# Channels as 128 + 64, Gram matrices rearranged by their stores, and the last stage's weights loaded two stages earlier

### Which function is being tuned?

```python
qkv = (x @ qkv_w.T + qkv_b).reshape(Bs, Ns, 3, H, d).transpose(2, 0, 3, 1, 4)   # 12 heads of 16
q, k, v = (qkv[0], qkv[1], qkv[2])
qgr = jnp.linalg.qr(q, mode='reduced')[0]
kgr = jnp.linalg.qr(k, mode='reduced')[0]
dots = jnp.einsum('bhnd,bhmd->bhnm', qgr, kgr)
attn_g = dots * dots * grassman_scale
cat = jnp.concatenate([attn_g, attn_g], axis=1)
mixed = jnp.einsum('oc,bcnm->bonm', conv_w, cat) + conv_b[None, :, None, None]
attn = jax.nn.softmax(mixed, axis=-1)
out = jnp.einsum('bhnm,bhmd->bhnd', attn, v)
...
h = jnp.einsum('bsd,hd->bsh', x, _quant_weight(W1)) + b1      # weights rounded to 8-bit integers x scale
h = _fq(jax.nn.gelu(h, approximate=False), s_gelu, -128.0, 127.0)
y = _fq(jnp.einsum('bsh,dh->bsd', h, _quant_weight(W2)) + b2, s_out, -128.0, 127.0)
```

### What does the change do?

In `qkv` the channels are cut as 128 + 64. The 64 remaining channels of the second token tile are put on partitions 64 to 127, those of the first on 0 to 63, each with its own copy of the weights. The bias leaves the products and is added by VectorE, which evicts all of q, k and v; ScalarE no longer evicts any of q and k. Gram matrices go out by six DMAs an image on GpSimd's queue, which write them as [side, head, 16x16], and `factor` reads each side with one DMA. The weights of `ffn` are loaded in `factor` on ScalarE's queue, and rounded at the start of `attend`.

```diff
+            def store_gram(i, b):
+                g = 2 * i + b
+                pool.wait_ge(gram_out[b], i + 1)
+                pool.sem_inc(pool_fence)
+                for c in range(HG):
+                    at = HD * (c % 2)
+                    pool.dma_start(scratch["gram"][g].rearrange("t h s -> (t h) s")[c::HG].rearrange("r (i d) -> i r d", i=HD),
+                                   gram[b][HD * c:HD * c + HD, :, at:at + HD]).then_inc(gram_stored[b], 16)
...
+            def rest_of(b, t):
+                return normed_t[b][REST * t:REST * t + REST, REST_OF[t]:REST_OF[t] + tiles[t][1]]
             def project_qk(i, b):
                 g = 2 * i + b
                 pe.wait_ge(normed_t_done, g + 1)
+                pe.wait_ge(w_in, 80)
                 for t, rows in tiles:
                     pe.wait_ge(qk_out[t], g)
-                    for c in range(2):
-                        last = nc.tensor.matmul(qk_ps[t][0:rows, 0:2 * D], normed_t[b][0:C + 1 - c, c, T0 * t:T0 * t + rows],
-                                                w[0:C + 1 - c, c, 0:2 * D], start=c == 0, stop=c == 1)
-                    last.then_inc(qk_done[t], 1)
+                    nc.tensor.matmul(qk_ps[t][0:rows, 0:2 * D], normed_t[b][:, T0 * t:T0 * t + rows], w_main[:, 0:2 * D],
+                                     start=True, stop=False)
+                for t, rows in tiles:
+                    nc.tensor.matmul(qk_ps[t][0:rows, 0:2 * D], rest_of(b, t), w_rest[REST * t:REST * t + REST, 0:2 * D],
+                                     start=False, stop=True).then_inc(qk_done[t], 1)
...
-                nc.scalar.activation(normed_t[b][0:C, :, :], norm_ps[0:C, 0:2 * N].rearrange("p (c n) -> p c n", c=2),
-                                     ACT.Copy).then_inc(normed_t_done, 1)
+                nc.scalar.activation(normed_t[b][:, 0:N + T1], norm_ps[:, 0:N + T1], ACT.Copy)
+                nc.scalar.activation(normed_t[b][0:REST, N + T1:2 * N], norm_ps[0:REST, N + T1:2 * N], ACT.Copy)\
+                  .then_inc(normed_t_done, 1)
...
-                nc.vector.tensor_copy(qk[b][0:T1, 1, :], qk_ps[1][0:T1, 0:2 * D]).then_inc(qk_out[1], 1)
+                for t, rows in tiles:
+                    dve.wait_ge(qk_done[t], g + 1)
+                    nc.vector.tensor_tensor(qk[b][0:rows, t, :], qk_ps[t][0:rows, 0:2 * D], bias[0:rows, 0:2 * D],
+                                            ALU.add).then_inc(qk_out[t], 1)
...
-            for h in range(H):
-
-                f = HD * (h % HG)
-                eng.dma_start(gram[part, h, :].rearrange("b (i d) -> b i d", i=HD),
-                              scratch["gram"][:, f:f + HD, 2 * t + h // HG, f % QUAD:f % QUAD + HD]).then_inc(gram_in, 16)
+            eng.dma_start(gram[part], scratch["gram"][:, t]).then_inc(gram_in, 16)
...
             load(act, 1)
+            WEIGHTS = ("w1", "w2", "ident", "b1", "b2", "s_gelu", "s_out")
+            for name in WEIGHTS:
+                act.dma_start(weights[name][:], io[name]).then_inc(weights_in, 16)
...
+            quantise_weights()
             attention_walk(dve, image)
```

More of the change, by code:

```diff
@@ L561, in two @@
             return [make(f"{name}{b}", *a) for b in range(2)]
-        w = sb("w", [C + 1, 2, 3 * D])
+        w_main = sb("w_main", [128, 3 * D])
+        w_rest = sb("w_rest", [128, 3 * D])
+        bias = sb("bias", [128, 3 * D])
         ident = sb("ident", [128, 128])
@@ L571, in qkv @@
         normed = two(sb, "normed", [128, 2, D])
-        normed_t = two(sb, "normed_t", [C + 1, 2, N])
+        normed_t = two(sb, "normed_t", [128, 2 * N])
         qk = two(sb, "qk", [128, 2, 2 * D])
@@ L579, in qkv @@
         qk_ps = two(ps, "qk_ps", [128, 512])
-        v_ps = ps("v_ps", [128, 512])
+        v_ps = two(ps, "v_ps", [128, 512])
         gram_ps = ps("gram_ps", [128, 512])
         turn_ps = ps("turn_ps", [128, 2, 512])
-        w_in, setup, dve_step, fence = sem("w_in"), sem("setup"), sem("dve_step"), sem("fence")
+        w_in, bias_in, setup, dve_step, fence = (sem(n) for n in ("w_in", "bias_in", "setup", "dve_step", "fence"))
+        pool_fence = sem("pool_fence")
         h_in, moments_done, std_done, normed_done, turned = (two(sem, n) for n in (
@@ L594, in qkv @@
         tiles = ((0, T0), (1, T1))
+        REST = D - 128
+        REST_OF = (N + T1, N)
         @block.sync
         def _(sp):
-            sp.dma_start(w[0:C], io["qkv_w"][0:C]).then_inc(w_in, 16)
-            sp.dma_start(w[C:C + 1], io["qkv_w"][C:C + 1]).then_inc(w_in, 16)
-            sp.dma_start(ident[:], io["ident"]).then_inc(w_in, 16)
             def load(i, b):
@@ L607, in load @@
                 sp.dma_start(h[b][NP - T0:T1, 1, :], io["txt"][g]).then_inc(h_in[b], 16)
+            sp.dma_start(ident[:], io["ident"]).then_inc(w_in, 16)
+            sp.dma_start(w_main[0:C], io["qkv_w"][0:C, 0]).then_inc(w_in, 16)
+            sp.dma_start(w_main[C:128], io["qkv_w"][0:128 - C, 1]).then_inc(w_in, 16)
+            for half in (0, REST):
+                sp.dma_start(w_rest[half:half + REST], io["qkv_w"][128 - C:C, 1]).then_inc(w_in, 16)
+            row = io["qkv_w"][C:C + 1, 0]
+            sp.dma_start(bias[:], bass.AP(row.tensor, row.offset, [[0, 128], [1, 3 * D]])).then_inc(bias_in, 16)
             def store_v(i, b):
@@ L635, in _ @@
             for b in range(2):
-                nc.gpsimd.memset(normed_t[b][:], 1.0).then_inc(setup, 1)
                 nc.gpsimd.memset(moments[b][:], 1.0).then_inc(setup, 1)
+            def store_gram(i, b):
[6 more added lines that the diff above has]
+                                   gram[b][HD * c:HD * c + HD, :, at:at + HD]).then_inc(gram_stored[b], 16)
+            in_pairs(pool, B, store_gram)
+            for b in range(2):
+                pool.wait_ge(gram_stored[b], 16 * HG * B // 2)
         @block.tensor
         def _(pe):
-            pe.wait_ge(w_in, 48)
-            pe.wait_ge(setup, 5)
+            pe.wait_ge(w_in, 16)
+            pe.wait_ge(setup, 3)
             def turn_normed(i, b):
@@ L648, in turn_normed @@
                 for t, rows in tiles:
-                    for c in range(2):
-                        last = nc.tensor.transpose(norm_ps[0:C, N * c + T0 * t:N * c + T0 * t + rows],
-                                                   normed[b][0:rows, t, C * c:C * c + C], ident[0:rows, 0:rows])
-                last.then_inc(turned[b], 1)
+                    nc.tensor.transpose(norm_ps[:, T0 * t:T0 * t + rows], normed[b][0:rows, t, 0:128],
+                                        ident[0:rows, 0:rows])
+                nc.tensor.transpose(norm_ps[0:REST, REST_OF[0]:REST_OF[0] + T0], normed[b][:, 0, 128:D], ident[:])
+                nc.tensor.transpose(norm_ps[:, REST_OF[1]:REST_OF[1] + T1], normed[b][0:T1, 1, D - 128:D],
+                                    ident[0:T1, 0:T1]).then_inc(turned[b], 1)
+            def rest_of(b, t):
+                return normed_t[b][REST * t:REST * t + REST, REST_OF[t]:REST_OF[t] + tiles[t][1]]
             def project_qk(i, b):
@@ L666, in project_v @@
                 for t, rows in tiles:
-                    for c in range(2):
-                        last = nc.tensor.matmul(v_ps[0:rows, D * t:D * t + D], normed_t[b][0:C + 1 - c, c, T0 * t:T0 * t + rows],
-                                                w[0:C + 1 - c, c, 2 * D:3 * D], start=c == 0, stop=c == 1)
+                    nc.tensor.matmul(v_ps[t][0:rows, 0:D], normed_t[b][:, T0 * t:T0 * t + rows], w_main[:, 2 * D:3 * D],
+                                     start=True, stop=False)
+                for t, rows in tiles:
+                    last = nc.tensor.matmul(v_ps[t][0:rows, 0:D], rest_of(b, t),
+                                            w_rest[REST * t:REST * t + REST, 2 * D:3 * D], start=False, stop=True)
                 last.then_inc(v_used[b], 1)
@@ L697, in _ @@
         def _(act):
-            act.wait_ge(setup, 5)
+            act.wait_ge(setup, 3)
             def norm(i, b):
@@ L722, in back @@
                                      ACT.Copy).then_inc(qk_t_out[b], 1)
-            staged(act, B, (0, norm), (2, copy_qk), (1, copy_normed), (3, back))
+            staged(act, B, (0, norm), (1, copy_normed), (3, back))
         @block.vector
         def _(dve):
-            dve.wait_ge(setup, 5)
+            dve.wait_ge(setup, 3)
             def statistics(i, b):
@@ L757, in copy_qkv @@
                 g = 2 * i + b
-                dve.wait_ge(qk_done[1], g + 1)
+                dve.wait_ge(bias_in, 16)
                 dve.wait_ge(qk_used[b], i)
-                nc.vector.tensor_copy(qk[b][0:T1, 1, :], qk_ps[1][0:T1, 0:2 * D]).then_inc(qk_out[1], 1)
+                dve.wait_ge(top_stored[b], 16 * i)
+                dve.sem_inc(fence)
+                for t, rows in tiles:
+                    dve.wait_ge(qk_done[t], g + 1)
+                    nc.vector.tensor_tensor(qk[b][0:rows, t, :], qk_ps[t][0:rows, 0:2 * D], bias[0:rows, 0:2 * D],
```

(95 more changed lines are left out.)

49 lines of the change are left out of this document (3 added, 46 removed).

### What did one profiled run look like?

How to read it: one execution, slowest core, us unless ns; L and a number is a source line. 1 busy time by engine, 2 the same in 40 slices (tenths; PEclk the granted TensorE clock), 3 DMA queues, 4 the chain that set the end, 5 groups by cost and what they waited for, 6 DMA issues and landing times. The chain is left out here.

```text
span 3072.6 us, 84868 instructions
## 1 busy us (share of the span) xinstructions
PE 2599.3 (85%) x28296; PEld 1532.7 (50%) x28296; DVE 2292.9 (75%) x4455; ACT 1921.4 (63%) x3844; POOL 1004.4 (33%) x1746
## 2 busy tenths in 40 slices
PE   7888888679999102999999999999999994777786
PEld 3444433357777101555555555555555552445454
DVE  7999999944444593577777777777777774888887
ACT  5656566433333001678888888888888872777776
POOL 0000000000000502567677777776777660000000
PEclk9888889889999655699999999999999996999998
DMA  2222222134444603477778777877787761122221
GB/s 72 62 63 67 63 68 63 49 104 131 131 131 129 73 0 95 122 167 174 169 172 179 172 171 171 179 173 170 171 179 171 172 160 51 54 77 69 69 84 62
DMA packets 342597, 356.28 MB, mean 116 GB/s; under 512 B 191212, under 2 KB 274253, under 8 KB 342415
## 3 DMA queue, kind: packets, MB, share of 16 engines
q0 software_dynamic: 125920, 180.22, 25.9%
q1 hardware_dynamic: 176446, 164.15, 19.5%
q10 hardware_dynamic: 40176, 11.21, 1.8%
HBM read 114.51 MB, written 71.96 MB: 61 GB/s over the span
## 5 line engine op out<-in xcount | busy, mean ns | idle before, releaser
L1195 POOL DMA_DIRECT2D d_by_query<-d_by_head x1536 | 885.4, 585 | 390.9 <-PE d_mix_ps L1253 321.5
L1433 DVE TENSOR_REDUCE d_low<-d_mix_ps 128x2 f32<-128x456 f32 x768 | 450.7, 628 | 382.2 <-PE d_mix_ps L1253 382.0
L1380 ACT ACTIVATE d_prob<-d_mix_ps,d_low 128x228 f32<-128x228 f32 x1536 | 567.0, 452 | 150.0 <-DVE d_low L1433 137.4
L1443 DVE COPY d_prob_t<-d_turn_ps 128x480 f32<-128x480 f32 x768 | 465.7, 648 | 2.7 <-PE d_turn_ps L1267 2.6
L1253 PE MATMUL d_mix_ps<-d_by_query,d_mix_w 64*64 64x456 f32 x3072 | 415.3, 580 | 7.0 <-DMA d_by_query<-d_by_head 4.4
L1372 ACT ACTIVATE d_by_head<-d_dots_ps 120x1368 f32<-120x1368 f32 x256 | 335.9, 1312 | 112.1 <-PE d_dots_ps L1238 112.0
L1267 PEld LDWEIGHTS d_turn_ps<-d_ident,d_prob 60*128 60x128 f32 x6144 | 224.5, 140 | 285.4 <-issue 285.4
L1643 PE MATMUL e_hid_ps<-e_part,e_w1q 96*128 96x384 bf16 x1368 | 283.8, 354 | 83.1 <-DVE e_part L1796 83.1
L1238 PE MATMUL d_dots_ps<-d_k_on,d_q_on 16*120 16x228 f32 x3072 | 277.9, 388 | 8.9 <-issue 5.8
L1267 PE MATMUL d_turn_ps<-d_ident,d_prob 60*128 60x60 f32 x6144 | 276.3, 231 | 2.1 <-issue 1.3
L1225 PE MATMUL d_dots_ps<-d_qk_t,d_rinv_wide 32*32 32x228 f32 x3072 | 84.3, 374 | 184.1 <-POOL d_rinv_wide L1174 182.4
(11 more groups left out here) (168 smaller groups left out, 4178.0 us busy)
## 6 DMA issues: line engine op xcount, KB each, us to landing
d_by_query<-d_by_head POOLq DMA_DIRECT2D x1536, 106.9 KB, 4.9
s_qk_t<-b_qk_t SPq DMA_DIRECT2D x64, 342.0 KB, 3.0
d_qk_t<-s_qk_t SPq DMA_DIRECT2D x64, 342.0 KB, 3.3
a_window<-windows SPq DMA_DIRECT2D x49, 306.0 KB, 2.8
a_patch_t<-patches_t SPq DMA_DIRECT2D x49, 256.0 KB, 3.0
e_h<-s_h SPq DMA_DIRECT2D x38, 288.0 KB, 3.5
e_h_again<-s_h SPq DMA_DIRECT2D x38, 288.0 KB, 2.9
out<-e_res POOLq DMA_DIRECT2D x38, 288.0 KB, 3.2
```

The source lines that it names most:

```text
L1195: pool.dma_start(by_query[b][to:to + HG * (SUB - 1) + 1:HG], by_head[k][SLOTS * SUB * s:SLOTS * SUB * (s + 1), slot, :]).then_inc(relayed[ ...
L1380: last = nc.scalar.activation(prob[q % 2][s][:, c, 0:N], mix_ps[s][:, N * c:N * c + N], ACT.Exp, scale=-1.0, bias=low[q % 2][:, s, c:c + 1])
L1433: nc.vector.tensor_reduce(low[q % 2][:, s, :], mix_ps[s][:, 0:2 * N].rearrange("p (c n) -> p c n", c=2), AX_X, ALU.min).then_inc(lows_done, 1)
L1443: nc.vector.tensor_copy(prob_t[b][:, :, :, at:at + 4 * SUB], view(turn_ps[u][:], [4 * SUB * H, 2], [4 * SUB, H], [1, 4 * SUB]))\
```

### What were the times without the change?

| what | value |
|---|---|
| time, median of 3 runs | 3063.1 us (3059.57 to 3068.26) |
| the profiled execution's own time, and its span | 3074.29 us, 3072.6 us |
| busy: TensorE / VectorE / ScalarE / GpSimd | 85% / 75% / 63% / 33% |
| projection stage, 930 to 1000 us: TensorE / VectorE / ScalarE busy, DMA share, GB/s | 70.0 / 33.92 / 26.07 of 70 us, 0.46, 129 |
| factor stage, 1070 to 1090 us: VectorE busy, granted clock | 18.52 of 20 us, 0.50 |
| attention, 2460 to 2480 us: DMA share, GB/s | 0.71, 172 |
| GpSimd's issue of one relay DMA in attention (line 1195) | 585 ns, 1536 of them |
| last eviction of q/k in the projection stage (line 760, 100x384) | 558 ns |
| VectorE's idle time before its first reduction in attention (at 1227.02 us) | 45.21 us |

### What was predicted before the run?

TensorE, never idle in the projection stage, was taken to set its pace, 5.9 us an image falling to 5.2. Savings of 42 - 4 + 9 + 14 = 61 us gave 3002 us, expected between 2975 and 3032.

### Faster or slower?

Change in run time: -1.0%.

| what | before | after |
|---|---|---|
| time, median of 7 runs each | 3061.76 us (3059.57 to 3068.26) | 3028.5 us (3023.57 to 3045.5) |
| ratio after / before, 95% interval | | 0.9899 (0.9877 to 0.992) |
| the profiled execution's span | 3072.6 us | 3025.2 us |

The change saves 33.3 us, about half of the 61 us forecast. The two spans differ by more, 47.4 us, because the profiled execution of before was 12 us over its median: in attention its granted clock was still 0.86 on average from 1240 to 1400 us, where that of after was 0.99 in the stretch as far behind its stage's start.

What follows compares the result with a forecast made beforehand.

Steps and rivals of the forecast that it cites:

- 61 us forecast: Whole kernel: total saving, 42 - 4 + 9 + 14 us, giving 3002 us.
- The projection's term, 42 us less 4: Projection stage: half-array passes save 0.69 us an image, 42 us over 62; weight loads and last six stores cost 4.
- the efficiency: Projection stage: 64-row passes overlap at 77%, from attention's 1.00 us against 0.77; gives back 0.46 us q/k, 0.23 v.
- VectorE's added eviction and the six stores of an image: Projection stage: VectorE some 3.7 us an image, GpSimd's six issues 3.5 us, both below the new 5.2 us.
- off the path: Attention's start: the weights' rounding moves there, where VectorE idles 45 us, and costs no time.
- the way to a slower end: Projection stage: 64-byte stores cost over 1.1 us an issue, setting a 6.9 us image, 3105 us; slower given 0.04.
- The factor stage's 9 us: Factor stage's start: two contiguous 0.79 MB loads at 230 GB/s replace 24 gathers taking 20.6 us; 9 us saved.
- The last stage's 14 us: Last stage's start: without the weights' rounding, first split needs about 11 us instead of 25; 14 us saved.

### Why was the prediction right in direction and twice too large in size?

The main cause of the 33 us is the projection stage, as forecast: TensorE sets its pace, and an image went from 5.91 to 5.47 us. With the old projection put back into the changed kernel it took 3057.85 us (ratio to before 0.9983) instead of 3028.5 (0.9899), so by the ratios the split alone is worth 26 us. The early weights, undone alone, are worth about 5 us, within the scatter, and the rearranged Gram stores nothing that the runs resolve. What pays in the split is that the 64-row passes of the two token tiles run at once in the two halves of the array: with both in one half an image took 6.43 us and the kernel 3095.82 us, slower than before.

Point by point:

- **The projection's term, 42 us less 4: the step that failed is the efficiency.** The forecast took 77% from attention's 64x64 passes (1.00 us where perfect overlap would be 0.77) and applied it as a share, for 0.69 us an image (43 us over 62 images, written as 42). It came out at 0.44, and with 2.1 and 6.6 us lost at the stage's start and end the stage gave 18 us by the two traces instead of 38.

  The runs show that the overlap itself is complete (0.97 us an image between one half and two, exactly the four passes it hides), and that the loss is a fixed price wherever TensorE goes from full passes to 64-row ones or back, 0.53 us an image for the two stretches. On q/k's 64-row passes the share came out right, 0.84 us where it gives 0.85; on v's it did not, 0.52 instead of 0.42, and the forecast had nothing for the full passes beside them (q/k's four took 1.41 us instead of 1.30, v's 0.77 instead of 0.71) nor for the transposes (0.45 instead of 0.40). With one stretch instead of two, by order alone, an image took 5.24 us and the kernel 3012.92 us. A fixed price weighs more on v's passes of 0.16 us than on attention's of 0.39 us, and it is paid on both sides of a stretch; a share hid both. The Trainium skill, "TensorEngine Tiling (Array Packing)", section "Key Properties", says that changing the tiling mode, as opposed to the tile, drains the engine. The trace agrees in kind and gives the size, about 0.3 us for a stretch there and back; that the price is a drain is not shown.

  The 77% was a misreading besides: 1.00 us is the length of a record, which runs on while the next passes already stream. Attention's eight passes begin at 2002.27 us and the next ones at 2003.20, 0.93 us later. That is 83%, which as a share gives 0.78 us an image, still further off: the slip helped the forecast by luck.
- **VectorE's added eviction and the six stores of an image were rightly put off the path.** TensorE was busy throughout the stage's loop (230 of 230 us from 700 to 930 us), VectorE 145 us of them. With the old projection and the six stores an image took 5.90 us, as without them; an issue took GpSimd 0.51 us, far from the 1.1 us of the way to a slower end.
- **The factor stage's 9 us: near in size, and given back ahead of it.** The load shrank from 20.6 to 9.9 us. Of these 10.7 us 7.2 are the rearrangement's: with the 24 gathers put back in the changed kernel the load took 17.1 us, because the DMA engines moved more in the same time, and where those 3.5 us come from is open. And the stage may not start before the last image's stores have landed, and GpSimd has six of them to issue where SyncE had one: 9.9 us pass after the last eviction instead of 3.3. With the old stores and gathers alone put back, VectorE's factorisation started at 1014.58 us instead of 1014.42, and the kernel took 3026.96 us. The forecast put both ends of the projection stage at about 4 us, without a working; the start took 2.1 us, the end 6.6. About half of the 6.6 is a pause of GpSimd of 3.17 us between the second and the third of the last six stores. It is no accident of one run: it stands there in all six kernels with these stores, and in the changed kernel it comes after 128, 254 and 380 of the 384 issues (before those at 773.22, 887.81 and 999.95 us). What it is stays open.
- **The last stage's 14 us: there, at 16.7, but "off the path" was wrong for where the work went.** VectorE was idle at attention's start, as said; GpSimd was not free. The reduction across partitions waited 6.2 us on GpSimd, ahead of the first image's relays, and while VectorE rounded the weights six relays took GpSimd 2.2 us longer to issue; the relays ended 33.8 us after the stage's start, not 29.7. And the reduction at the end of the token stage, which nobody touched, waits 5.8 us where it waited 0.15. The forecast had both at nothing. With the weights alone moved back the kernel took 3034.49 us, so the move is worth some 5 us and hardly more than the scatter of the runs.

The sum of the two traces by stage: token stage's end +5.6, projection +2.1 at its start, -26.9 from its first product to its last eviction, +6.6 at its end, factor stage -10.7, attention's start to the first product behind the relays +3.7, last stage's start -16.7: -36 us, where -33 was measured. What else parts the two spans, -17.5 us in the rest of attention and +6.4 us in the rest of the last stage, goes with granted clocks that were higher and lower there. Nothing ties it to the change: over the same stretch of attention the clock was 0.86 before and 0.99 after, but 0.84 in the changed kernel with one more reduction at its end, and 1.00 with the weights alone moved back. That 3028.5 us lies inside the range of 2975 to 3032 owes to its width: the projection stage gave half of what was forecast.

### What carries over to other kernels?

Here passes with half the contraction rows overlapped fully in the two halves of the array, but every change between full and half passes had a fixed price (some 0.3 us there and back): put all half passes of a step next to each other, and take the price from a trace as microseconds per change, not as a share of the stream. When work moves to a stage in which its engine idles, look at the other engine that the work passes through and at what the work slows there: here GpSimd, not VectorE, was on the path. And a gather that is split over an earlier loop is free only if its cost in the loop's last iteration, for which the next stage waits, is counted too (here 6.6 us against 7.2).

### What did the runs show of the hardware that was not expected?

- A reduction across partitions on GpSimd waited 5.75 to 6.37 us, with nothing in the profile to wait for, in the six kernels with a reduction at attention's start: there, and (but for the kernel with one more reduction at its end) in the token stage too, ordinary GpSimd operations (tensor-tensor, copy) had come after the last such reduction. In the token stage it waited 0.15 us in the three kernels whose launch ends with a reduction and stores alone. A launch so leaves its mark on the next one: a reduction added at the end, whose result nobody reads, took the 5.8 us out of the token stage (one run). The next tensor-tensor operation after attention's reduction waited as well, 6.62 to 7.39 us in the six kernels, with only DMA issues between them.
- The Trainium skill, "GPSIMD Engine Reference", section "Instruction dispatch", gives about 6 us for the first call of a freshly loaded GpSimd kernel, without an instruction that the profile shows. The trace agrees in size; that it is such a load is inferred, since no record shows one. That the ordinary operation behind it pays again is seen in these traces.
- While VectorE's rounding passes over weights in SBUF ran, six of GpSimd's DMA issues took 0.74 to 1.35 us each, and from the end of the passes 0.58 us (in the kernel with the weights moved back, without these passes there, 0.58 to 0.59 us from the second issue on). That the passes slow the issues is inferred from this coincidence, which the kernel with the old projection repeats.
